# Early-fusion transformer block: half pairs and images of 69 rows recast as whole pairs, tiles of 92 rows and 128-patch tiles, with two products in plain fp32

## The diff under test

A body now has eight slots, each taking all four images of one pair of heads through the softmax: each of its operations is issued once on twice the elements, with two buffers of `prob` where there were four of half the size. q and k of a pair are projected in the slot before its scores. Columns are packed (276, not 280). Rows outside attention lie in three tiles of 92 rather than four of 69. Tokens are computed in nine tiles of 128 patches across image borders, with the patches as the stationary operand and in plain fp32, so that they need no transposes back; they go to a DRAM tensor `h0`, from which `h_new` and `h_res` are loaded (`h_mid` is gone). Attention's output projection (`woa`, `wob`) and the experts' last product (`down`) are one plain fp32 pass each instead of three fp32r passes, without split weights, context or activations; 12 staged pieces remain. The output has a buffer of its own, and the loop is unrolled.

```diff
 def slot_jobs(...):                      # jobs of one slot (before: 16 slots of half a pair; after: 8 slots)
-    return *fill[:3], proj, fill[3]
+def slot_jobs(b, n):
+    m = PAIRS * b + n
+    f, a, k = b + 1, b, b - 1
+    qk = pair_job("q", m + 3) + pair_job("k", m + 3)
+    first = pair_job("vback", m + 1) + pair_job("vT", m + 2)
+    second = qk
+    tok = [("tok", t, 0) for t in ([0, 1] if b < 0 else [b + 2]) if t < XTILES]
+    if n == 0:
+        first += [("wob", k, 0)]
+        second = [("wob", k, 1)] + qk
+    elif n == 1:
+        first += [("aback", k, 0), ("aback", k, 1)]
+        second = tok + qk
+    elif n == 2:
+        second = qk + [("xb", k, 0), ("xb", k, 1), ("logit", k, 0)]
+    elif n == 3:
+        first += [("u", k, 0), ("v", k, 0)]
+        second = qk + [("u", k, 1), ("v", k, 1)]
+    elif n == 4:
+        first += [("u", k, 2), ("v", k, 2)]
+        second = qk + [("u", k, 3), ("v", k, 3)]
+    elif n == 5:
+        first += [("xf", f, 0), ("xf", f, 1), ("woa", a, 0)]
+        second = qk + [("wT", k, 0)]
+    elif n == 6:
+        first += [("mix", k, i) for i in range(FT)]
+        second = qk + [("woa", a, 1)]
+    else:
+        first += [("down", k, 0)]
+        second = [("down", k, 1)] + qk + [("yback", k, 0), ("yback", k, 1)]
...
-        Wtok = pair_of("Wtok", [P, KT, D])
+        Wtok = sb("Wtok", [P, KT, D])
-        Wo = pair_of("Wo", [P, PAIRS, D])
+        Wo = sb("Wo", [P, PAIRS, D])
-        Wdown = pair_of("Wdown", [P, FT, D])
+        Wdown = sb("Wdown", [P, FT, D])
-        prob = sb("prob", [S, 4, 4, S])
+        prob = [sb(f"prob{i}", [S, 2 * GB, S]) for i in range(2)]
-        ctxT = pair_of("ctxT", [P, PAIRS, COLS])
+        ctxT = sb("ctxT", [P, PAIRS, COLS])
-        psS, psT, psC, psD = pb("psS", 2), pb("psT", 1), pb("psC", 2), pb("psD", BANKS)
+        psS, psT, psC, psD = pb("psS", 2), pb("psT", 2), pb("psC", 1), pb("psD", BANKS)
-        pieces = tok_pieces + qkv_pieces[:4]
...
+        pieces = qkv_pieces + up_pieces
...
 (sync: what moves)
-                    sp.dma_start(h_res[:], h_mid[:]).then_inc(res_loaded, 16)
...
-                    sp.dma_start(h_mid[:], h_new[:]).then_inc(mid_loaded, 16)
+            def store_tok(t):
+                sp.wait_ge(tok_final, t + 1)
+                for img, row, at, count in RUNS[t]:
+                    sp.dma_start(h0[img, row:row + count, :], tokx[t % 2][at:at + count, :]).then_inc(tok_stored, 16)
+            def load_new(g):
+                sp.wait_ge(tok_stored, 16 * RUNS_UPTO[g + 1])
+                sp.wait_ge(txt_copied, 16 * (g + 1))
...
+                at_least(sp, ln_out["front"], 2 * g)
+                sp.dma_start(h_new[:], group_rows(h0, g)).then_inc(new_loaded, 16)
+            def load_res(g):
+                sp.dma_start(h_res[:], group_rows(h0, g)).then_inc(res_loaded, 16)
+            def store_out(g):
+                for i in range(2):
+                    job = Job("yback", g, i)
+                    sp.wait_ge(taken[job.bank], job.before + 1)
+                sp.dma_start(group_rows(out, g), y[:]).then_inc(stored, 16)
...
+            for b in range(0, GROUPS + 2):
+                if 0 <= b - 2:
+                    store_out(b - 2)
+                if 0 <= b - 1 < GROUPS:
+                    load_res(b - 1)
...
 (tensor)
                 if kind == "tok":
-                    for kt in range(KT):
-                        pe.matmul(ps[:, 0:2 * PCOLS], Wtok[0][:, kt, P * i:P * i + P],
-                                  x_pix[:, kt, :, :], start=(kt == 0), stop=False)
-                        mm = pe.matmul(ps[:, PCOLS:2 * PCOLS], Wtok[1][:, kt, P * i:P * i + P],
-                                       x_pix[:, kt, 0, :], start=False, stop=(kt == KT - 1))
-                elif kind == "tback":
...
+                    for kt in range(KT):
+                        mm = pe.matmul(ps[:, 0:D], xt[g % 2][:, kt, :], Wtok[:, kt, :], start=(kt == 0), stop=(kt == KT - 1))
...
                 elif kind in ("woa", "wob"):
...
-                            pe.wait_ge(ctx_lo, g * PAIRS + (p + 1 - (0 if kind == "woa" else PAIRS)))
-                        mm = three(ps[:, 0:COLS], [w[:, p, P * i:P * i + P] for w in Wo],
-                                   [c[:, p, :] for c in ctxT], p == first, p == first + HALF - 1)
+                            pe.wait_ge(ctx_ready, g * PAIRS + p + 1)
+                        mm = pe.matmul(ps[:, 0:COLS], Wo[:, p, P * i:P * i + P], ctxT[:, p, :],
+                                       start=(p == first), stop=(p == first + HALF - 1))
...
                 elif kind == "down":
-                        mm = three(ps[:, 0:COLS], [w[:, t, P * i:P * i + P] for w in Wdown],
-                                   [x[:, t, :] for x in sT], t == 0, t == FT - 1)
+                        mm = pe.matmul(ps[:, 0:COLS], Wdown[:, t, P * i:P * i + P], act_f[:, t, :],
+                                       start=(t == 0), stop=(t == FT - 1))
...
+            def scores(m):
+                g, p = divmod(m, PAIRS)
+                wait_taken(Job("q", g, p), Job("k", g, p))
+                at_least(pe, scores_summed, m)
+                for b in range(GB):
+                    for h in range(2):
...
+            for b in BODIES:
                 for n in range(SLOTS):
...
+                    if alive(m + 2):
+                        scores(m + 2)
+                    if alive(m):
+                        context(m)
+                    for j in first:
+                        dense(*j)
+                    if alive(m + 1):
+                        probs_transposed(m + 1)
+                    for j in second:
+                        dense(*j)
 (scalar, vector, gpsimd: per slot one addition of the bias, maximum, subtraction, exp, sum and
  multiplication on 69x552 elements, where before two of each on 69x276)
```

More of the change, by code:

```diff
@@ L90, in projections @@
[L90 to L111, removed]
@@ L114, in slot_jobs @@
[L114 to L122, removed]
-    return *fill[:3], proj, fill[3]
-def body_jobs(g):
-    return [j for n in range(SLOTS) for part in slot_jobs(g, n) for j in part]
@@ L130 @@
-SIDED = ("tok", "xf", "xb", "logit", "wT")
-BANKS = 3
[L132 to L144, removed]
-class Job:
[L151 to L166, removed]
@@ L169, in projected, with pair_job @@
[L169 to L177, removed]
+BANKS = 3
+REP = -(-(P + NPATCH - 1) // NPATCH)
+def pair_job(kind, m):
+    return [(kind, m // PAIRS, m % PAIRS)] if 0 <= m < ALL else []
+def slot_jobs(b, n):
[28 more added lines that the diff above has]
+        second = [("down", k, 1)] + qk + [("yback", k, 0), ("yback", k, 1)]
+    there = [[j for j in part if j[0] == "tok" or 0 <= j[1] < GROUPS] for part in (first, second)]
+    return there[0], there[1]
@@ new lines, with __init__ @@
+BODIES = range(-1, GROUPS + 1)
+ORDER = [j for b in BODIES for n in range(SLOTS) for part in slot_jobs(b, n) for j in part]
+SIDED = ("xf", "xb", "logit", "wT")
+NUMBER = {j: i for i, j in enumerate(ORDER)}
+SIDES = {j: i for i, j in enumerate(j for j in ORDER if j[0] in SIDED)}
+class Job:
+    def __init__(self, kind, g, i):
+        self.number = NUMBER[kind, g, i]
+        self.bank = self.number % BANKS
+        self.before = self.number // BANKS
+        self.sided = SIDES.get((kind, g, i), 0) + 1
@@ L187, in build @@
+RUNS = [runs_of(t) for t in range(XTILES)]
+RUNS_UPTO = [sum(len(r) for r in RUNS[:t + 1]) for t in range(XTILES)]
+def build(nc, xp, txt, wtok, btok, cls, pos, gamma, beta, wqkv, wo, table, gatew, wup, wdown, onehot, h0, posrep, out):
     with ExitStack() as ctx:
@@ L221, in build @@
[L221 to L229, removed]
@@ L256, in build @@
[L256 to L263, removed]
-        select_f = act_f[0:E, :, 0:P]
@@ new lines, in build @@
+        post = [sb(f"post{i}", [P, D]) for i in range(2)]
+        tokx = [sb(f"tokx{i}", [P, D]) for i in range(2)]
+        h_new = sb("h_new", [RT, TILES, D])
+        h_res = sb("h_res", [RT, TILES, D])
+        xn = sb("xn", [RT, TILES, D])
+        XT = pair_of("XT", [P, KD, COLS])
+        ln = {k: dict(st=sb(f"st_{k}", [P, n, 6]), mv=sb(f"mv_{k}", [P, n, 2]), ve=sb(f"ve_{k}", [P, n]),
+                      rs=sb(f"rs_{k}", [P, n]), nm=sb(f"nm_{k}", [P, n]))
+              for k, n in (("cls", 1), ("tok", 2), ("front", TILES), ("back", TILES))}
@@ new lines, in build @@
+        aT = sb("aT", [P, KD, COLS])
+        wo_part = sb("wo_part", [P, KD, COLS])
+        th = sb("th", [P, COLS])
+        above = sb("above", [RT, TILES, E, E])
+        same = sb("same", [RT, TILES, E, E])
+        logit_a, logit, rank, keep, gate = (sb(k, [RT, TILES, E]) for k in ("logit_a", "logit", "rank", "keep", "gate"))
+        top = sb("top", [RT, TILES])
+        wsum = sb("wsum", [RT, TILES])
+        wrec = sb("wrec", [RT, TILES])
+        wT = pair_of("wT", [E, COLS])
+        act_f = sb("act_f", [P, FT, COLS])
@@ new lines, in build @@
+        probsT_done, probsT_ready, ctx_done, ctx_ready = map(
```

(228 more changed lines are left out.)

870 lines of the change are left out of this document (341 added, 529 removed).

## What the kernel has to compute

```python
tok = einsum('bnd,de->bne', patchify(x, 16), W) + b
h = layernorm(concat([cls, tok], 1) + pos) * gamma + beta
h = concat([h, txt], 1)                       # (32, 69, 256)
n = layernorm(h); q, k, v = n @ Wq, n @ Wk, n @ Wv      # 16 heads of 64
probs = softmax(q @ k.T / 8 + position_bias)
h = h + (probs @ v) @ Wo
n = layernorm(h)
logits = n @ gate_w; topv, topi = top_k(logits, 2); w = softmax(topv)
s = silu(n @ Wu[e]) * (n @ Wv[e])             # 8 experts of 64
h = h + sum over the two of w * (s @ Wo[e])
```

## The kernel as it stood

| | |
|---|---|
| time, median of 3 | 644.71 us (644.51 to 645.53) |
| the profiled execution | 644.93 us, span 642.9 us |
| TensorE busy | 579.0 us (90%), 5802 products |
| weight loads | 524.0 us (81%) |
| VectorE | 438.2 us (68%), 1240 instructions |
| ScalarE | 326.6 us (51%), 838 |
| GpSimd | 245.1 us (38%), 348 |
| granted TensorE clock, mean | 0.949 |
| from 217 to 283 us | TensorE 64.34 of 66 us, VectorE 49.01, clock 1.00 |
| 0 to 83 us / 550 to 617 us / 617 to 643 us | TensorE 57.59 / 49.14 / 17.70 us, clock 0.88 / 0.80 / 0.70 |

### Its profile

How to read it: one execution, slowest core, us unless ns; L and a number is a source line. 1 busy time by engine, 2 the same in 40 slices (tenths; PEclk the granted TensorE clock), 3 DMA queues, 4 the chain that set the end, 5 groups by cost and what they waited for, 6 DMA issues and landing times.

```text
span 642.9 us, 16629 instructions
## 1 busy us (share of the span) xinstructions
PE 579.0 (90%) x5802; PEld 524.0 (81%) x5802; DVE 438.2 (68%) x1240; ACT 326.6 (51%) x838; POOL 245.1 (38%) x348
## 2 busy tenths in 40 slices
PE   1975989999999999999999999999999999998375
PEld 1965878898889888888889888888889888887274
DVE  2755696688668975797668875897679776663342
ACT  3145556456545564555545564556455554653031
POOL 4014354535333533444343533453444433442020
PEclk9879889999999999999999999999999999995766
DMA  4423110000011000200011001100010001000100
GB/s 145 126 67 108 53 61 27 30 1 3 1 36 53 0 0 21 68 0 0 5 48 36 0 0 35 53 0 0 18 43 0 0 2 53 2 1 1 35 2 18
DMA packets 8881, 18.49 MB, mean 29 GB/s; under 512 B 880, under 2 KB 4292, under 8 KB 8852
## 3 DMA queue, kind: packets, MB, share of 16 engines
q1 hardware_dynamic: 8852, 18.11, 9.0%
HBM read 11.32 MB, written 2.26 MB: 21 GB/s over the span
## 4 chain that ended last, share of the span: by engine, by line
PE 66%; DMA 15%; DVE 11%; issue 3%; ACT 2%; POOL 1%; SPq 1%; DVEq 0%; POOLq 0%
PE psD L414 14%; PE psD L415 11%; PE psD L416 11%; DMA h_res<-h_mid 7%; PE psS L517 6%; PE psC L540 6%; DMA out<-xn 5%; PE psT L527 4%; PE psD L433 3%; PE psD L458 3%; DMA gate_f<-gatew 1%; PE psD L475 1%; PE psD L495 1%; PE psD L435 1%; DMA h_mid<-h_new 1%
## 5 line engine op out<-in xcount | busy, mean ns | idle before, releaser
L1015 POOL TENSOR_TENSOR prob<-prob,rc 69x276 f32<-69x276 f32 x128 | 83.2, 650 | 192.6 <-DVE rc L930 192.5
L1003 POOL TENSOR_TENSOR prob<-prob,mx 69x276 f32<-69x276 f32 x128 | 85.8, 670 | 116.4 <-DVE mx L944 116.4
L414 PE MATMUL psD<-XT_hi,Wqkv_hi 128*128 128x280 f32 x384 | 123.4, 321 | 6.7 <-DVE h_res L756 2.5
L415 PE MATMUL psD<-XT_lo,Wqkv_hi 128*128 128x280 f32 x384 | 113.3, 295 | 0.0
L416 PE MATMUL psD<-XT_hi,Wqkv_lo 128*128 128x280 f32 x384 | 113.1, 294 | 0.0
L935 DVE TENSOR_TENSOR prob<-psS,bias 69x276 f32<-69x276 f32 x128 | 56.0, 438 | 64.9 <-PE psS L517 63.1
L414 PEld LDWEIGHTS psD<-XT_hi,Wqkv_hi 128*128 128x128 f32 x384 | 73.8, 192 | 12.8 <-DVE h_res L756 4.1
L415 PEld LDWEIGHTS psD<-XT_lo,Wqkv_hi 128*128 128x128 f32 x384 | 74.0, 193 | 0.0
L416 PEld LDWEIGHTS psD<-XT_hi,Wqkv_lo 128*128 128x128 f32 x384 | 73.8, 192 | 0.0
L517 PE MATMUL psS<-K,Q 64*69 64x69 f32 x1024 | 60.5, 237 | 9.4 <-DVE prob L935 9.3
L517 PEld LDWEIGHTS psS<-K,Q 64*69 64x69 f32 x1024 | 42.4, 138 | 30.0 <-issue 26.1
(11 more groups left out here) (146 smaller groups left out, 1353.4 us busy)
## 6 DMA issues: line engine op xcount, KB each, us to landing
x_raw<-xp SPq DMA_DIRECT2D x8, 432.0 KB, 3.3
stage<-wqkv SPq DMA_DIRECT2D x8, 384.0 KB, 3.8
h_mid<-h_new SPq DMA_DIRECT2D x8, 276.0 KB
h_res<-h_mid SPq DMA_DIRECT2D x8, 276.0 KB
out<-xn SPq DMA_DIRECT2D x16, 138.0 KB
h_new<-txt SPq DMA_DIRECT2D x8, 128.0 KB, 2.2
stage<-wup SPq DMA_DIRECT2D x4, 256.0 KB, 2.8
stage<-wtok SPq DMA_DIRECT2D x2, 384.0 KB, 4.3
```

What stands on the lines that cost most here:

```text
L414: pe.matmul(out_ap, w[0], x[0], start=first, stop=False)
L415: pe.matmul(out_ap, w[0], x[1], start=False, stop=False)
L1003: pool.tensor_tensor(pr, pr, mx[:, m % 4, :].unsqueeze(2).to_broadcast((S, 4, S)), ALU.subtract).then_inc(shifted, 1)
L1015: pool.tensor_tensor(pr, pr, rc[:, m % 4, :].unsqueeze(2).to_broadcast((S, 4, S)), ALU.mult).then_inc(probs_ready, 1)
```

## A guess before measuring

TensorE was taken to set the time, busy about 65 of every 67 us at clock 1.00. From 644.7 us, 1 more for its work, 8 less at the start and 8 less at the end gave about 630 us, range 608 to 654.

## Timing with the edit

The kernel now needs 2.1% more time.

The new kernel takes 660.15 us (median of 4, 657.99 to 661.29) where the kernel before took 645.12 us in the same runs: a ratio of 1.021 (95% interval 1.0169 to 1.0251), slower by some 15 us. The forecast was 630 us, in a range of 608 to 654. One execution of a run further down (649.37 us, 2.4% above the fastest of the same kernel) fell in a slower state and is left out of the time and the ratio given there.

The account below looks back on a forecast made before the run.

Parts of the forecast that it names:

- 3 us of waits per group, nearly what is idle today: Steady part: TensorE waits about 0.6 us each for ScalarE's copies, plus late gates; 3 us per group, offset by today's idle.
- strongest way to slower: Softmax chain: doubled operations, only two buffers, in-order engines; 3 us more stall per group, 654 us; slower overall given 0.26.
- What plain fp32 costs: Output projection and experts' last product: 0.39 to 0.47 us per product, 0 to 16 us more, 12 taken.
- The start, forecast at 8 us less: Beginning: seven staged weight pieces and the h_mid copy wait go, DRAM trips come; about 8 us less.
- The end, forecast at 8 us less: End of the chain: h_res loads from DRAM without waiting for the output store; about 8 us less.
- Less work on TensorE: Fewer columns save some 3 us, token transposes about 8, way-back transposes and logit products about 6.
- the token products: Token products on TensorE, on nine tiles of 128 patches: about 4 us more.
- the 1 us more of the sum: TensorE's work as a whole, staying within a few us of before: entered as 1 us more in the sum.

## Review

### Why the prediction was wrong

**The main cause.** The new kernel is 15 us slower (660.15 against 645.12 us) because two costs of some 20 us each outweigh what the rest of the rewrite saves. One is the late gates: with the last steps of the gates moved one slot earlier on VectorE, and nothing else changed, it took 642.15 us, 18 us less. The other is plain fp32: with three fp32r passes put back in the two products (on rounded operands, no low halves made) it took 637.89 us, 22 us less. With both it took 621.40 us, 39 us less, so the two add within the spread of the runs, and what is left of the rewrite is 23 us faster than the kernel before (with low halves unmade, whose work on ScalarE and VectorE a full version would have to find room for).

**"3 us of waits per group, nearly what is idle today": the step that failed.** The forecast set the new waits of TensorE (three of 0.6 us behind ScalarE's copies, and the late gates) against the idle time of the kernel before and booked the difference at next to nothing. It was wrong in the size, in the comparison, and in that it left out the clock. From 163 to 522 us, five groups of the new kernel, TensorE was idle for 23.0 us, 4.6 us a group: 2.0 us for the gates, 1.05 us for the low halves ahead of the gate logits, which the forecast did not have, and three waits of 0.5 us, about as forecast. The kernel before was idle for 9.2 us in the same stretch, 1.8 us a group and not 3, in pieces of at most 0.8 us, and its clock stood at 1.00. The new kernel's clock was 0.94 there, and behind one wait of 2.00 us it was 0.53 for 10.4 us. Over the whole run, span times missing clock gives an upper bound of what the clock cost: 642.9 us at 0.949 is 33 us, 658.4 us at 0.897 is 68 us (upper, since some of it fell on idle time).

What the gates' wait did is read from the pages with it and without it: the span fell by 16.5 us (658.4 to 641.9), of which 8.1 us are TensorE's busy time (575.0 to 566.9), the same instructions at a higher clock, and 8.4 us its idle time (83.4 to 75.0). The gates' waits alone were 17.1 us; other waits took part of their place. The low clock does not come from the fp32 products alone: the kernel before with them put in kept 1.00 from 150 to 500 us. The Trainium skill ("TensorE: Matmul & The Clock Gate", What's actually happening) states that half clock is the default and activity releases it; the trace agrees as far as it goes, in that a dense stretch ran at 0.53 behind a wait of 2.00 us and at 1.00 where the wait was taken out. Busy in the profile is not enough for full clock, though, as the products of 16 columns below show.

The forecast's own strongest way to slower was near the mark in part. It named the softmax chain with its two buffers, held up by engines that take their work in order, and 3 us more stall a group, 654 us. TensorE was idle for 2.8 us a group more than before. No wait for the softmax itself shows in the steady part, but one for the gates, whose last steps stood on VectorE behind a softmax sum that waited for exp.

**What plain fp32 costs: the right direction, the size too small.** The forecast took 0.39 to 0.47 us a product from the score products and booked 12 us for 192 products. It is 0.485 us: in both traces four products stand as eight records that take 1.94 to 1.96 us. The twelve fp32r passes that they replace took 1.63 us in the kernel before, so that four products cost 0.33 us more, some 16 us in all; against passes at their closest pitch, 0.128 us each, it would be 19 us. In the kernel before alone it made 13 us (658.50 us), in the new one 22 us. The trap for a reader is the count. A plain fp32 product is two instructions in the trace (256 records of the output projection in the new kernel, for 128 products; the 5802 of the kernel before are records too). The forecast read the eight records of a set of scores as eight products, two at a time; the kernel has four there, each of two records. That its figure came as near as 0.47 us is therefore luck. An expectation written after the result fell into the trap the other way, at 0.245 us a product. The Trainium skill ("FP8 and Floating Point Precision", TensorE Precision Notes) says that true fp32 makes four passes through the array; four passes of 0.128 us would be, as an estimate, 0.51 us, and the traces' 0.485 us come near it.

**Where the 15.5 us of the profiled executions lie.** The first gates are transposed on TensorE at 165.2 us in the kernel before and at 163.0 us in the new one. From there to the last gates of the steady part, five groups, it is 349.8 against 358.9 us, and from there to the end 127.9 against 136.5 us: 2.2 us gained at the start, 9.1 us lost in five groups, 8.6 us lost behind them.

**The start, forecast at 8 us less, gained about 2 us.** Seven fewer staged pieces and no copy to `h_mid` do shorten it, and a wait of 5.3 us of the kernel before, ahead of the scores for VectorE, is gone. But the clock of the first 83 us is 0.81 instead of 0.88, and TensorE waits 5.3 us for the first normalised rows instead of 2.7 us. Their statistics stand behind the position bias, 69 products in 138 records at 15 to 29 us (the kernel before ran 14 of the products at 13 us and the other 55 at 23 to 33 us). What each of these is worth was not tested by a run of its own.

**The end, forecast at 8 us less, was 8.6 us longer.** The forecast had the load of `h_res` no longer wait for the store. It does not, but it does wait for the last use of the rows that it overwrites, and it takes 8.9 us where store and copy took 11.2 us; TensorE waits 10.2 us there instead of 12.5 us. From the gates of the last group but one to those of the last, the stretch that holds this load, the new kernel needs 45.6 us and the kernel before 46.2 us, so that the change in the load is worth 0.6 us and not 8. The loss lies ahead of it: from the last gates of the steady part to the next, 73.2 us (521.9 to 595.1) against 63.8 us (515.0 to 578.8), at a clock of 0.88 against 1.00, with a wait of 3.6 us for the gates at its end.

**Less work on TensorE: right as a whole.** Fewer transposes, columns and logit products should save 17 us, and the token products cost 4 us. That the rewrite without its two costs runs 23 us under the kernel before bears the direction out. The token products can be read from the traces: at full clock a tile takes 2.46 us, nine make 22 us, where eight groups took 3.0 us each, 24 us; they gained 2 us. The other terms were not measured singly. With the 12 us of the fp32 products the terms add to 1 us less and not to the 1 us more of the sum, which changes little.

**What stayed open.** Why the clock falls is shown for one place only. The gates' wait was 2.0 us in each of six groups of the steady part; behind four of them the clock fell, behind the two that ended at 380.9 and 452.2 us it was 1.00 for the next 11 us. It also falls without a wait: in the position bias of the new kernel, 69 products of 16 columns in a row, TensorE was busy without a break from 15.05 to 28.7 us, and the clock was 0.50 from 18.0 us on; in the kernel before it fell in the same work, to 0.52 at 27.0 to 32.6 us. Other short stretches at half clock begin at the gate logits, where short waits meet products of 8 and 16 columns. Filling part of the wait ahead of them with the products of k gained nothing (661.38 us), since the wait moved to the rows and the bank that were now needed sooner; together with the earlier gates it gave 638.83 us, with the clock still at 0.96 in the steady part. The kernel before runs 16 such products in a row with no wait ahead of them at 1.00, so that they are not enough by themselves; whether the waits are was not tried.

### What to carry to other kernels

On a kernel whose TensorE runs at full clock, price a new wait at its length plus what the clock may do behind it, from the rows at both levels: here the place of a few small operations on VectorE was worth 18 us, and it could be read off as a finished gate standing behind a sum that waited for exp. Before replacing three fp32r passes by one plain fp32 product, count the records of one product in the trace and compare with the kernel's code: four products of 276 to 280 columns took 1.96 us against 1.63 us. And take out a cost of work and a cost of waiting, each alone and then both together; that shows whether they are the same time.

### What the runs showed of the hardware

The clock fell behind a short wait: 2.00 us of idle TensorE, in a stretch otherwise busy, was followed by 10.4 us at a granted clock of 0.53, with a pass every 0.22 instead of 0.13 us. It did not always: behind equal waits of 2.00 us that ended at 380.9 and 452.2 us the clock was 1.00 for the next 11 us, and what made the difference was not found. It also fell while TensorE did not wait: it was busy for 10.70 of 10.70 us (18.0 to 28.7 us) with products of 16 columns, at a granted clock of 0.50. A plain fp32 matmul with a 128 x 128 weight and 276 to 280 columns is two records and 0.485 us at full clock.
